# Attention's end in a transformer tower: heads projected two steps behind, buffers and copies rearranged

**Profile.** How to read it: one execution, slowest core, us unless ns; L and a number is a source line. 1 busy time by engine, 2 the same in 40 slices (tenths; PEclk the granted TensorE clock), 3 DMA queues, 4 the chain that set the end, 5 groups by cost and what they waited for, 6 DMA issues and landing times.

```text
span 231.4 us, 4344 instructions
## 1 busy us (share of the span) xinstructions
PE 211.2 (91%) x1533; PEld 159.8 (69%) x1533; DVE 160.9 (70%) x373; ACT 134.0 (58%) x235; POOL 79.5 (34%) x75
## 2 busy tenths in 40 slices
PE   7599899998757999899999999999999889889993
PEld 2257577766656887688888888888887465469973
DVE  4574573588897598978787878787885676594323
ACT  5283456887567556676767676767693242445520
POOL 0004982024246100053526262626244643470000
PEclk9999999999999999999999999999999999999999
DMA  6999405957670000423232414120200000000003
GB/s 175 296 355 303 172 0 112 195 107 148 132 225 0 3 0 3 110 79 80 101 99 86 104 78 107 74 93 0 91 3 0 3 1 0 0 0 3 0 0 91
DMA packets 28065, 19.83 MB, mean 86 GB/s; under 512 B 23696, under 2 KB 25040, under 8 KB 27920
## 3 DMA queue, kind: packets, MB, share of 16 engines
q1 hardware_dynamic: 28048, 19.61, 30.2%
HBM read 15.90 MB, written 3.70 MB: 85 GB/s over the span
## 4 chain that ended last, share of the span: by engine, by line
PE 71%; DVE 14%; DMA 5%; POOL 3%; ACT 2%; issue 2%; SPq 1%; DVEq 0%; ACTq 0%
PE banks L585 17%; PE banks L587 16%; PE banks L586 16%; DMA x_in<-x_cols 3%; PE banks L935 3%; PE banks L696 3%; PE banks L609 2%; DMA rel_sb<-rel_dram 2%; PE banks L593 2%; POOL rstd L282 2%; PE banks L957 2%; DVE xn L1055 1%; PE banks L599 1%; PE banks L747 1%; DVE onehot L1303 1%
## 5 line engine op out<-in xcount | busy, mean ns | idle before, releaser
L478 ACT ACTIVATE banks<-banks,b 128x512 f32<-128x512 f32 x64 | 40.5, 663 | 20.1 <-PE banks L587 17.8
L1152 DVE TENSOR_TENSOR hid_lo<-banks,hid_hi 128x512 fp32r<-128x512 f32 x64 | 40.9, 680 | 0.0
L308 POOL TENSOR_TENSOR w_lo<-raw,w_hi 128x1024 fp32r<-128x1024 f32 x8 | 19.2, 2406 | 42.2 <-ACT w_hi L489 41.6
L1161 DVE CAST hid_hi<-banks 128x512 fp32r<-128x512 f32 x32 | 21.9, 685 | 16.2 <-ACT banks L478 16.2
L585 PE MATMUL banks<-xt_hi,w_hi 128*128 128x512 f32 x64 | 25.9, 404 | 1.0 <-DVE hid_lo L1152 0.9
L599 PE MATMUL banks<-idle 128*128 128x512 bf16 x94 | 25.0, 406 | 1.2 <-DVE idle L992 1.2
L326 POOL TENSOR_TENSOR acc<-acc,scaled 128x512 f32<-128x512 f32 x15 | 19.4, 1290 | 18.3 <-DVE scaled L1207 18.1
L587 PE MATMUL banks<-xt_hi,w_lo 128*128 128x512 f32 x64 | 25.2, 394 | 0.0
L587 PE MATMUL banks<-hid_hi,w_lo 128*128 128x512 f32 x64 | 25.2, 394 | 0.0
L586 PE MATMUL banks<-hid_lo,w_hi 128*128 128x512 f32 x64 | 25.2, 394 | 0.0
L586 PE MATMUL banks<-xt_lo,w_hi 128*128 128x512 f32 x64 | 25.2, 394 | 0.0
(11 more groups left out here) (198 smaller groups left out, 427.1 us busy)
## 6 DMA issues: line engine op xcount, KB each, us to landing
raw<-moe SPq DMA_DIRECT2D x8, 512.0 KB, 4.8
comb_bc<-comb_dram SPq DMA_DIRECT2D x8, 512.0 KB, 4.3
m<-moe SPq DMA_DIRECT2D x1, 2060.0 KB, 8.9
rel_dram<-pos_sb SPq DMA_DIRECT2D x8, 256.0 KB, 3.1
rel_sb<-rel_dram SPq DMA_DIRECT2D x16, 128.0 KB, 3.4
x_in<-x_cols SPq DMA_DIRECT2D x2, 512.0 KB, 6.2
rel_dram<-pads SPq DMA_DIRECT2D x4, 256.0 KB, 7.2
qw<-qkv_w SPq DMA_DIRECT2D x1, 768.0 KB, 9.1
```

Of the source, the lines that this page charges most:

```text
L308: pool.tensor_tensor(w_lo[j][:], raw[j][:], w_hi[j][:].bitcast(F32), ALU.subtract)\
L478: act.activation(bank[ft][:], bank[ft][:], ACT.Silu, bias=b1[j][:, ft:ft + 1]).then_inc(S["silu"], 1)
L1152: dve.tensor_tensor(hid_lo[:, c, ft], bank[ft][:], hid_hi[:, c, ft].bitcast(F32), ALU.subtract)\
L1161: dve.tensor_copy(hid_hi[:, c, 2 * pair + 1], bank[2 * pair + 1][:]).then_inc(S["h_hi"], 1)
```

**Old kernel.**

| | before |
|---|---|
| median of 3 runs | 233.57 us (231.68 to 234.35) |
| profiled execution, its own time | 233.91 us |
| its span in the profile | 231.4 us |
| PE busy | 211.2 us (91%) |
| VectorE (DVE) busy | 160.9 us (70%) |
| ScalarE (ACT) busy | 134.0 us (58%) |
| POOL busy | 79.5 us (34%) |
| granted TensorE clock | 0.998 |

**Reference program.**

```python
h = h + attn(layernorm(h))
#   a = softmax((q @ k.T + relative(q @ emb.T)) * 64 ** -0.5 + causal_mask)
#   attn = (a @ v).reshape(b, s, 512) @ out_w + out_b
h = h + ffn(layernorm(h))
#   w, idx = top_k(x @ Wg + bg, 2); w = softmax(w)
#   y[e] = silu(x @ W1[e] + b1[e]) @ W2[e] + b2[e]
#   ffn = sum over the chosen e of w[e] * y[e]
```

**Modification.**

1. The mix is done for tile t-2 in step t instead of t-3, so the loops of PE and VectorE have one step less; the mix moves into a function of its own.
2. In the last but one PE step the transposes of the normalised first half come ahead of the transposes of the last probabilities, and VectorE's split of the result ahead of its residual step.
3. POOL computes rstd of the first half ahead of tile 6 instead of tile 7, and normalises tiles 0 and 1 itself, ahead of its products for tiles 6 and 7; VectorE normalises tiles 2 and 3 only. The waits on the normalised tiles are counted anew.
4. ScalarE copies all four value tiles of the second half; before, VectorE copied two of them.
5. ScalarE's table for silu is loaded after its attention loop instead of within step 7.
6. The attention's buffers are declared in another order, so that the experts' buffers for the hidden layer lie over buffers that are dead earlier (q, the relative scores, the weights) and no longer over the values and the scores; ScalarE's wait for the last mix ahead of the first silu is gone.

```diff
@@ -62,7 +62,7 @@
              "eps_abs", "eps_sqrt", "eps_sign", "eps_root", "noise_outer", "noisy_w", "noisy_b", "pe_bias", "out_bias",
              "gate_full", "inner_full", "gate", "gate_cap", "gate_exp", "gate_log", "gate_sum", "gate_sigmoid",
              "gated_inner", "mixed", "embed_full", "h_ready",
-             "ln_stats", "ln_moments", "ln_eps", "ln_rstd", "ln_out",
+             "ln_stats", "ln_moments", "ln_eps", "ln_rstd", "ln_out", "ln_out_pool",
              "turned", "xt_hi", "xt_lo", "qkv_w_hi", "qkv_w_lo",
              "qkv_full", "q_ready", "k_ready", "k_ready_dve", "v_ready", "v_ready_act", "emb_full", "emb_ready",
              "scores_full", "pos_ready", "qk_ready", "rel_added", "row_max", "shifted", "probs", "prob_sum",
@@ -136,18 +136,18 @@
 
         with ExitStack() as att:
             k_emb = sb(att, "k_emb", NP, B + 1, L)
+            q_sb = sb(att, "q_sb", NP, B, L)
+            pos_sb = sb(att, "pos_sb", NREL, 2 * NP, L)
+            rel_sb = sb(att, "rel_sb", NREL, 2 * NP, L)
+            qw_hi = sb(att, "qw_hi", 3 * HEADS * HD, dt=F32R)
+            qw_lo = sb(att, "qw_lo", 3 * HEADS * HD, dt=F32R)
+            qw = sb(att, "qw", 3 * HEADS * HD)
+            pw = sb(att, "pw", HEADS * HD)
+            pads = sb(att, "pads", 2 * NP, L)
             v_sb = sb(att, "v_sb", NT, HEADS * HD)
             score = sb(att, "score", NS, NP, 2, L)
             probs_t = sb(att, "probs_t", 2, NP, P)
             heads_t = sb(att, "heads_t", 3, NP, P)
-            q_sb = sb(att, "q_sb", NP, B, L)
-            qw_hi = sb(att, "qw_hi", 3 * HEADS * HD, dt=F32R)
-            qw_lo = sb(att, "qw_lo", 3 * HEADS * HD, dt=F32R)
-            qw = sb(att, "qw", 3 * HEADS * HD)
-            pw = sb(att, "pw", HEADS * HD)
-            pos_sb = sb(att, "pos_sb", NREL, 2 * NP, L)
-            rel_sb = sb(att, "rel_sb", NREL, 2 * NP, L)
-            pads = sb(att, "pads", 2 * NP, L)
             srow = sb(att, "srow", 3, NT, 8)
 
 
@@ -313,8 +313,12 @@
 
             for t in range(NT):
                 a = score[:, t % NS].rearrange("p n b j -> p (n b) j")
-                if t == 7:
+                if t == 6:
                     rstd_of(1, 0)
+                    pool.wait_ge(S["ln_rstd"], 3)
+                if t >= 6:
+                    pool.tensor_scalar(xn[:, t - 6], h_b[:, t - 6], mv[:, 1, t - 6, 0:1], rstd[:, 1, t - 6:t - 5],
+                                       ALU.subtract, ALU.mult).then_inc(S["ln_out_pool"], 1)
                 pool.wait_ge(S["prob_rsum"], t + 1)
                 pool.tensor_tensor(a, a, srow[:, 2, t].unsqueeze(2).broadcast_to([P, 8, L]), ALU.mult)\
                     .then_inc(S["normed"], 1)
@@ -439,10 +443,14 @@
             exps(0)
             copy_scores(4)
             exps(1)
-            for t in range(2):
-                act.wait_ge(S["qkv_full"], 12 + 2 * NP + t + 1)
-                act.activation(v_sb[:, TH + t], bank[qkv_bank(12 + 2 * NP + t)][:], ACT.Copy).then_inc(S["v_ready_act"], 1)
+            def copy_v(tiles):
+                for t in tiles:
+                    act.wait_ge(S["qkv_full"], 12 + 2 * NP + t + 1)
+                    act.activation(v_sb[:, TH + t], bank[qkv_bank(12 + 2 * NP + t)][:], ACT.Copy).then_inc(S["v_ready_act"], 1)
+
+            copy_v((0, 1))
             copy_scores(5)
+            copy_v((2, 3))
             for t in range(NT + 1):
                 if t >= 1:
                     act.wait_ge(S["probs_turned"], t)
@@ -450,8 +458,6 @@
                         act.wait_ge(S["heads_full"], t - 2)
                     act.activation(probs_t[:, (t - 1) % 2].rearrange("p n j -> p (n j)"), bank[4][:], ACT.Copy)\
                         .then_inc(S["probs_t"], 1)
-                if t == NT - 1:
-                    act.activation(spare[:, 2:3], mhalf[:, 0:1], ACT.Silu).then_inc(S["table"], 1)
                 if 2 <= t + 1 < NT:
                     exps(t + 1)
                 if t and t + 5 < NT:
@@ -466,6 +472,7 @@
                         act.activation(heads_t[:, (t - 1) % 3, :, b2 * L:(b2 + 1) * L],
                                        bank[5 + b2][:, 0:NP * L].rearrange("p (n i) -> p n i", n=NP), ACT.Copy)\
                             .then_inc(S["heads_t"], 1)
+            act.activation(spare[:, 2:3], mhalf[:, 0:1], ACT.Silu).then_inc(S["table"], 1)
 
 
             def silus(e, c, j):
@@ -488,7 +495,6 @@
                 act.wait_ge(S["y_full"], 2 * e)
                 act.activation(w_hi[j][:], raw[j][:], ACT.Copy).then_inc(S["w_hi"], 1)
 
-            act.wait_ge(S["mixed_full"], NT)
             silus(0, 0, 0)
             turned_hi(3, 7, slice(HALF, TOK))
             for c in range(2):
@@ -542,7 +548,7 @@
 
             def high_tokens(c):
                 tiles = slice(c * TH, (c + 1) * TH)
-                act.wait_ge(S["ln_out"], 3 * NT + (c + 1) * TH)
+                act.wait_ge(S["ln_out"], 3 * NT + (c + 1) * TH - 2)
                 act.activation(xn_hi[:, tiles], xn[:, tiles], ACT.Copy).then_inc(S["xn_hi"], 1)
 
             high_tokens(0)
@@ -589,7 +595,10 @@
             def turn(k, c, b, src):
 
                 for t in range(TH):
-                    pe.wait_ge(S["ln_out"], (2 * k + c) * TH + t + 1)
+                    if k == 1 and c == 0 and t < 2:
+                        pe.wait_ge(S["ln_out_pool"], t + 1)
+                    else:
+                        pe.wait_ge(S["ln_out"], (2 * k + c) * TH + t + 1 - (2 if k else 0))
                     last = pe.transpose(bank[b][:, t * P:(t + 1) * P], src[:, c * TH + t], ident)
                 last.then_inc(S["turned"], 1)
 
@@ -671,10 +680,10 @@
                     pe.wait_ge(S["q_ready"], 4 * c + m + 1)
                 elif m < 8:
                     pe.wait_ge(S["k_ready"] if c else S["k_ready_dve"], m - 3)
-                elif c and m < 10:
+                elif c:
                     pe.wait_ge(S["v_ready_act"], m - 7)
                 else:
-                    pe.wait_ge(S["v_ready"], 4 * c + m - 7 - 2 * c)
+                    pe.wait_ge(S["v_ready"], m - 7)
 
             def scores(t):
 
@@ -721,8 +730,23 @@
                     three(bank[ft][:], w_hi[j][:, w], w_lo[j][:, w], xt_hi[:, cols], xt_lo[:, cols])\
                         .then_inc(S["p1_full"], 1)
 
-            for t in range(NT + 3):
-                if t == NT + 2:
+            def mix_heads(t):
+
+                pe.wait_ge(S["heads_t"], 2 * (t + 1))
+                if t == 0:
+                    wait_item(23)
+                else:
+                    pe.wait_ge(S["h1_ready"], t)
+                for np_ in range(NP):
+                    last = mm(bank[7][:, 0:X], heads_t[:, t % 3, np_], sml[:, WO + np_ * X:WO + (np_ + 1) * X],
+                              start=np_ == 0, stop=np_ == NP - 1)
+                last.then_inc(S["mixed_full"], 1)
+
+            for t in range(NT + 2):
+                if t == NT:
+                    pe.wait_ge(S["qk_ready"], NT)
+                    turn(1, 0, 2, xn)
+                if t == NT + 1:
                     pe.wait_ge(S["xt_lo"], 3)
                     up(0, 0, 0, first=True, parts=(0,))
                 if 1 <= t <= NT:
@@ -737,24 +761,14 @@
                     last.then_inc(S["probs_turned"], 1)
                 if t == 2:
                     scores(7)
-                if 3 <= t:
-                    pe.wait_ge(S["heads_t"], 2 * (t - 2))
-                    if t == 3:
-                        wait_item(23)
-                    else:
-                        pe.wait_ge(S["h1_ready"], t - 3)
-                    for np_ in range(NP):
-                        last = mm(bank[7][:, 0:X], heads_t[:, (t - 3) % 3, np_], sml[:, WO + np_ * X:WO + (np_ + 1) * X],
-                                  start=np_ == 0, stop=np_ == NP - 1)
-                    last.then_inc(S["mixed_full"], 1)
-                if t == NT:
-                    pe.wait_ge(S["qk_ready"], NT)
-                    turn(1, 0, 2, xn)
+                if t >= 2:
+                    mix_heads(t - 2)
                 if 1 <= t <= NT:
                     pe.wait_ge(S["probs_t"], t)
-                    if t > TH:
-                        pe.wait_ge(S["v_ready_act"], 2)
-                    pe.wait_ge(S["v_ready"], 4 if t <= TH else 6)
+                    if t <= TH:
+                        pe.wait_ge(S["v_ready"], 4)
+                    else:
+                        pe.wait_ge(S["v_ready_act"], 4)
                     if t == 1:
                         wait_item(21)
                         wait_item(22)
@@ -1048,10 +1062,10 @@
                 for t in range(c * TH, (c + 1) * TH):
                     norm_moment(k, t)
 
-            def norm_apply(k, c, src):
+            def norm_apply(k, c, src, some=slice(0, TH)):
 
                 dve.wait_ge(S["ln_rstd"], 2 * k + c + 1)
-                for t in range(c * TH, (c + 1) * TH):
+                for t in range(c * TH, (c + 1) * TH)[some]:
```

(28 more changed lines are left out.)

**Effect.** The kernel now needs 0.53% more time.

| | before | after |
|---|---|---|
| median of 20 runs each | 233.86 us (231.68 to 236.41) | 234.98 us (233.07 to 239.12) |
| ratio | | 1.0053, 95% interval 1.0029 to 1.0077 |
| profiled execution, its own time | 233.91 us | 233.79 us |
| its span | 231.4 us | 231.5 us |
| granted TensorE clock of it | 0.998 | 0.999 |

The account below looks back on a forecast made before the run. VectorE was taken to pace a ring of four engines up to the first expert. Terms of 0.5 and about 1 us won and 0.1 lost were put down as minus 0.7 off 233.57: 232.8 us, range 231.5 to 234.0.

Parts of the forecast that it names:

- the two tiles which POOL takes over, at 0.47 us each, fill gaps: POOL, late attention loop: normalising two tiles, about 0.47 us each by a sum of equal size, fits its gaps.
- the last softmax product comes 0.5 us earlier: POOL, last attention tile: product about 0.5 us earlier, waiting for the reciprocal of 72.02, not rstd, which ended at 72.82.
- One mix less between the transposed tokens and the router: PE, between transposed tokens and router: one mix of about 1 us leaves the stretch, where two stood.
- VectorE's wait for the first mix costs 0.1 us: VectorE, behind the last score tile: waits some 0.8 us for mix 0, mostly lost before anyway; 0.1 us loss counted.
- the table load and the extra value copies cost nothing: ScalarE: 1.28 us load moves behind the last heads copy, where it waited; two value copies fit its first-transposes wait.
- The sum: Whole kernel: minus 0.7 us, 0.5 to 0.9, off 233.57, with the expert loop behind it unchanged.
- The other side that it named: Attention loop: waiting for mix 0 delays every later round by 1.5 us against 0.7 gained; 234.4 us; no separate chance.
- The strongest rival, a changed clock: PE, from the follow-ups: longer idling ahead of last probabilities makes more executions lose clock, most below 0.995; no chance given.

**Why the prediction was wrong.**

The measured time went the other way: 1.2 us slower (ratio 1.0053, interval 1.0029 to 1.0077) where 0.7 us faster was forecast. The main cause is that POOL normalises a tile ahead of its softmax product for tile 6 (its multiplication by the reciprocal sums), and PE waits for that product. With VectorE normalising all four tiles and everything else of the change in place, the kernel took 233.49 us where the changed kernel took 234.7 us beside it (kernel before: 233.87 us). With POOL normalising tile 0 alone the loss stays (235.49 us), with tile 1 alone it is gone (233.23 us, kernel before 233.75 us).

Point by point:

- That the two tiles which POOL takes over, at 0.47 us each, fill gaps. This is the step that failed, for tile 0. There was no gap ahead of product 6: rstd, moved to the same place, took POOL from 68.14 to 69.93, and the reciprocal of tile 6 was there at 70.01; with rstd alone POOL waited 0.17 us. So even 0.47 us would have held up the product. The tile took 1.27 us; the 0.47 was that of a sum of two operands of the same shape beside an idle VectorE, but this is an operation with two scalars for each partition, beside a busy one. Product 6 started at 71.27 instead of about 70.1, and, being 1.04 us instead of 1.44, ended 0.8 us late; PE's transposes for tile 6 went back from 19.18 us after its first ones to 19.96. For tile 1 the step held: ahead of product 7 there is a gap of 0.80 us, and the tile took 0.80 us there. VectorE did not need the relief: with all four tiles on it (1.80 us together) PE had no wait for them.
- That the last softmax product comes 0.5 us earlier, since it no longer waits for rstd. With rstd alone moved it started 2.24 us after product 6, where it had started 2.73 us after it: 0.5 us earlier, as forecast. But PE had waited only 0.16 us for it, so no more than that could be won. In the changed order PE has its step for tile 6, the heads and the transposes of the normalised half in front of the last transposes, so the last ones come 2.6 us after those for tile 6 with tile 0, tile 1, both or none on POOL. The end hangs on product 6, and the prediction watched product 7.
- One mix less between the transposed tokens and the router, about 1 us. The mix is gone: from the transposes for tile 6 to those of h_b PE is busy 0.88 us less. But behind its last heads PE now waits 0.36 us for VectorE's split of the transposed tokens, a wait that the prediction did not have. With the 0.16 us above the stretch is shorter by 0.68 us (10.16 against 10.84). That this is the 0.7 forecast for the whole is chance.
- That VectorE's wait for the first mix costs 0.1 us. It was 0.3: with POOL out of it, PE reached tile 6 after 19.18 us instead of 18.87. VectorE idled 0.94 us for this mix and did its residual step, 0.75 us, a round earlier. The kernel before lost 0.66 us in a slow addition (1.33 us instead of 0.67) and 0.63 in waiting for relative scores, and this gave most of it back.
- That the table load and the extra value copies cost nothing. Right: these parts and the new buffers alone, on the kernel before, took 233.52 us (ratio 1.0002). The load runs from 77.85 to 79.13 and silu starts at 79.25, where it started at 79.24 before: silu no longer waits for the last mix but for the table, so the wait that was dropped brought nothing either.
- The sum. The terms that the prediction names, 0.5 and about 1 us won and 0.1 us lost, make 1.4 us, not the 0.7 that it puts down; it does not say what takes the other half.
- The other side that it named, 1.5 us lost to the wait for mix 0 and 234.4 us in all, is near the measured 234.98 by chance: that wait cost 0.3 us.

In sum, by the stretch from PE's first transposes to those of h_b: minus 0.68 (a mix less, with the two waits), plus 0.31 (mix 0), plus 0.78 (tile 0 on POOL), which is plus 0.41 us (30.12 against 29.71). Without POOL's tiles it is minus 0.39, and 0.4 us is also what the time showed (233.49 against 233.87, though its interval, 0.9958 to 1.001, holds no change).

The strongest rival, a changed clock, is not the main cause. Beside each other the changed kernel and the kernel before had granted clocks of 0.985 to 1.000 and 0.977 to 1.000, with 3 of 12 and 12 of 35 executions at 0.985 or below, and at clocks of 0.988 to 0.996 the changed one still had the longer span, 232.6 against 231.9 us (231.6 with VectorE normalising all four tiles). Idle matmuls in PE's new gaps brought 234.18 us, between the two. A part of the loss is not ruled out: with only tile 0 on POOL, 6 of 12 executions were at 0.985 or below, against 4 of 29 of the kernel before beside them, and none of the 24 of the changed kernel with no tile or only tile 1 on POOL. In an execution at 0.990 the clock stood at 0.64 of full in the window from 196 to 200 us, a mean that takes in time at the lower of the two levels, 1.2 GHz; PE had run short pieces of the last expert choice with idle matmuls between them. The Trainium skill, TensorE: Matmul & The Clock Gate, Part 1, describes two clock states that follow how busy the engine has been; the trace agrees in that the mean of a window fell, and it does not show why only some executions are hit.

What stays open: the stretch explains 0.4 us of a loss that the medians put at 0.8 to 1.1 us (by the interval of the ratio at least 0.7). Behind h_b both kernels take the same time to the end at full clock (149.0 us), and the parts that could act ahead of the loop cost nothing by themselves. One candidate, not shown: the 29.71 us of the kernel before hold VectorE's wait of 0.63 us for relative scores. In an execution of the kernel before with only the buffers, value copies and table load changed that wait was absent, and the stretch was 29.08 us; against that the changed kernel's 30.12 are 1.0 us longer. In how many executions the wait occurs is not known, and the same reckoning would make the kernel without POOL's tiles 0.2 us slower, which its median does not show. The rest of the difference is not tied to any row.

**What to carry to other kernels.**

Before work is moved into an engine's idle time, lay the moved pieces in order against the moment at which the next product of that engine is due; two pieces can share one gap only on paper. And ask which of the late products the consumer really waits for: here PE was in time for the last one in any case and late for the one before. A duration is borrowed only from the same operation with the same kinds of operands, next to the same neighbours.

**What the runs showed of the hardware.**

- On POOL a 128x128 subtraction and multiplication with two scalars for each partition took 1.27 us beside VectorE's 128x512 subtraction, 0.92 us beside VectorE's own normalisations and 0.80 us where VectorE reduced for most of it; a sum of two 128x128 operands took 0.47 us with VectorE idle. VectorE normalised two such tiles in 0.55 us.
- POOL and VectorE slow one another in pairs of operations. POOL's 128x512 product took 1.44 us beside VectorE's subtraction and 1.04 us with nothing of that kind beside it; a 128x4 addition took 0.66 us instead of 0.23 where VectorE added relative scores. VectorE's own addition of relative scores took 1.33 us beside a POOL product and 0.67 us with POOL idle. The Trainium skill, SBUF — State Buffer, section Who interferes with whom, says that a VectorE instruction with two inputs in SBUF contends with a POOL instruction that reads SBUF, and that a reduction doesn't; the rows agree: the 1.27, 1.44 and 0.66 us stand beside such an instruction, and the product for tile 6 that began at 71.27, beside a reduction, took 1.04 us.
- So a late POOL product is cheaper: it fell out of VectorE's subtraction and lost 0.8 us where it started 1.2 us late.
